# Routed rows that carry their destination, weight and self factor, in a kernel of token choice, retention and a routed feed-forward

## The chip, the cores and the metric

The kernel runs on 1 core of a Trainium2 chip. The metric is the device time in microseconds of one execution; several runs are made and their median is compared. Engines are named as in the profile: PE is TensorE, DVE is VectorE, ACT is ScalarE, POOL is GpSimd, SP is SyncE (here it only issues transfers).

## The reference

The input x has 128 rows of 256 tokens of 128 numbers. Of each block of 128 tokens the 16 with the highest scores are kept, so 4096 tokens are left, 32 in each of the 128 rows. They go through a retention with 8 heads and then through a feed-forward with 8 experts, of which each token uses two. Cut to what matters:

```python
scores = einsum('bsd,d->bs', x, W[0]) + b[0]
h = x at the top 16 tokens of each block of 128
n = layernorm(h)
h = h + silu(n @ W_G + group_norm(retention(n))) @ W_O
z = layernorm(h)                               # hn2 in the kernel
xn = layernorm(z) * ln_g + ln_b
top_p, top_i = top_k(softmax(xn @ Wg), 2)
conf = top_p / sum(top_p)
o = gelu(xn @ W1[e] + b1[e]) @ W2[e] + b2[e]   # for the two experts e
out = h + layernorm(z + sum(conf * o)) * out_g + out_b
```

## The kernel before

The program writes each engine's instructions out by hand and orders them by semaphores; no scheduler moves anything. What follows names lines as the profile does.

**First stage.** SP loads x in 16 chunks of 1 MB; VectorE, GpSimd and ScalarE make the scores; VectorE selects, and GpSimd gathers the selected tokens with indirect transfers (L394) into hsel. Weights are prepared beside it, by small operations of VectorE (L670 to L696), and the small weights are loaded on ScalarE's queue.

**Mix stage.** The 4096 tokens are 32 tiles of 128, in 8 groups (G) of 4 tiles (GT). In step i of the pipeline (`mix_schedule`, i from -2 to 10, the middle ones a loop) each engine works on several groups at different depths. VectorE finds the two experts of each token and their rank among the rows of the expert (L862), forms the row numbers (L866, L867), and ScalarE writes xhat, the normalised input of the experts, into xrow (L574). GpSimd then scatters the 8 tiles of routed rows of a group to a DRAM buffer `routed`, ordered by expert (L402). A row has XW = 130 numbers: 128 of xhat, the token number, and the choice, 0 or 1. ScalarE also stores hn2, the normalised h (L586 to L588).

**Slot stage.** The rows of the experts are worked off in 71 slots of 128 rows, each of one expert. A table, made on VectorE, gives each slot's first row and expert. `repeat` writes the first 4 slots out, then a loop with 4 slots a turn, then the rest. For a slot, SP loads 128 rows into xin (L356), PE transposes them (L1151), ACT scales them by ln_g and ln_b into xT (L609), VectorE copies the expert's W1 to w1_now two slots ahead (L943, with the expert's number read from the table by its sequencer, L942), PE multiplies (L1159), ACT makes the gelu (L617), and PE multiplies by W2 (L1171), after a matmul that puts the bias b2 of the expert into PSUM, as three bf16 parts (L1169). VectorE casts the token number and choice of the rows to integers (L953, ids) and copies the result out of PSUM (L957, yslot). GpSimd adds the two integers (L452, dest) and scatters the rows to a DRAM buffer `pairs`, at 2 x token + choice (L461).

VectorE's order in a slot is: ids, table read, w1_now, yslot. GpSimd's is: wait for yslot, dest of the slot after, scatter.

**Last stage.** For each group SP loads the pairs (L364, two groups ahead); ACT multiplies the first choice by its weight (L636), GpSimd the second (L474), VectorE adds them and hn2 (L970, L972), takes the statistics (L744, L747, L977), GpSimd raises the variance to the power -1/2 (L382), VectorE makes minus mean times that (L755), ACT normalises (L649), GpSimd multiplies by out_g (L487), VectorE adds h with out_b (L982), SP stores (L369). The weights conf of the two choices are made once, on VectorE and ACT between the mix and the slots.

## Time and profile before

| | us |
|---|---|
| median of 3 runs | 519.52 (518.69 to 520.95) |
| span of the profiled execution | 515.9 |
| PE, DVE, ACT, POOL busy in it | 301.5, 292.2, 250.8, 269.9 |
| first stage, about | 0 to 75 |
| mix stage, about | 75 to 290 |
| slot stage, about | 296 to 459 |
| last stage, about | 459 to 516 |

Busy times are sums over the whole span, and the stages have different limits, so the stretches of the rows below say more than the totals. A row of the timeline gives the start, the duration, engine, line and operation, what it writes and reads, and in brackets for how long the engine had been idle and what released it. Ends of matmuls are modelled; the starts are what to measure by.

### The profile page before, as it was taken

What the parts mean: (1) busy time and instruction counts of PE and PEld (TensorE: products, weight loads), DVE (VectorE), ACT (ScalarE), POOL (GpSimd) and SP (SyncE); (2) the same over time, 40 slices, a digit from 0 to 9 for tenths busy, and PEclk for the clock granted to TensorE, in tenths of its full rate; (3) what the DMA queues carried; (4) which work ended last, traced back from release to release, by engine and by line L of the source; (5) the groups of instructions that cost most, each with busy time, mean ns of one, the idle gap of its engine ahead of it and who ended that gap; (6) DMA issues with size and microseconds to landing.
All of it is one profiled execution on the core that took longest, in us unless ns stands there. A gap on an engine that the chain in (4) does not pass through costs nothing.

```text
span 515.9 us, 10995 instructions
## 1 busy us (share of the span) xinstructions
PE 301.5 (58%) x2520; PEld 251.8 (49%) x2521; DVE 292.2 (57%) x1333; ACT 250.8 (49%) x718; POOL 269.9 (52%) x311
## 2 busy tenths in 40 slices
PE   0000249771867768774331299999999999930000
PEld 0000125451745646654230299999999999920000
DVE  0998896847387787765425433333333333307882
ACT  0370133341655755451430277766776777624551
POOL 3433523088238558646775345555555465545653
PEclk9999987876788789665555599999999999975555
DMA  6978790011001001000011212222121222127211
GB/s 251 342 300 314 283 309 15 9 34 50 2 1 41 15 26 37 22 28 31 26 42 62 68 47 56 58 58 61 52 62 54 56 62 61 47 82 216 91 50 51
DMA packets 35161, 44.81 MB, mean 87 GB/s; under 512 B 5632, under 2 KB 29357, under 8 KB 33087
## 3 DMA queue, kind: packets, MB, share of 16 engines
q1 hardware_dynamic: 28080, 33.39, 19.7%
q0 software_dynamic: 5344, 10.57, 6.3%
q10 hardware_dynamic: 1710, 0.57, 0.5%
q8 instruction: 9, 0.15, 0.1%
q14 instruction: 18, 0.14, 0.1%
HBM read 33.34 MB, written 11.62 MB: 87 GB/s over the span
## 4 chain that ended last, share of the span: by engine, by line
PE 36%; DVE 17%; POOL 17%; issue 13%; DMA 7%; ACT 4%; DVEq 3%; SPq 1%; POOLq 0%; ACTq 0%
PE pscore L1171 15%; PE bank L1159 13%; DVE xring L716 7%; POOL routed L402 5%; POOL hsel L394 5%; POOL rstd L382 3%; PE pscore L1169 2%; PE bank L1014 2%; DVE prob L777 2%; DMA xring<-x 2%; DMA routed<-xrow,pos 2%; PE bank L1151 2%; DMA hsel<-x,index 1%; DVE stats L744 1%; POOL normw L427 1%
## 5 line engine op out<-in xcount | busy, mean ns | idle before, releaser
L461 POOL DMA_INDIRECT pairs<-yslot,dest x71 | 77.1, 1085 | 39.5 <-issue 37.4
L617 ACT ACTIVATE hid<-bank,w_now 128x128 f32<-128x128 f32 x284 | 80.9, 368 | 28.6 <-PE bank L1159 28.6
L1171 PE MATMUL pscore<-w_s,hid 128*128 x568 | 82.3, 288 | 0.0
L1159 PE MATMUL bank<-xT,w_now 128*128 128x128 f32 x568 | 76.9, 280 | 0.0
L402 POOL DMA_INDIRECT routed<-xrow,pos x64 | 62.8, 982 | 22.5 <-issue 17.5
L1171 PEld LDWEIGHTS pscore<-w_s,hid 128*128 128x128 f32 x568 | 68.8, 191 | 4.7
L1159 PEld LDWEIGHTS bank<-xT,w_now 128*128 128x128 f32 x568 | 70.7, 196 | 0.0
L716 DVE CUSTOM_DVE_ANT_0 xring<-xring,tokw 128x128 f32<-128x128 f32 x208 | 55.3, 330 | 11.7 <-DMA xring<-x 11.7
L943 DVE COPY w_now<-w_s 128x516 f32 x71 | 30.5, 429 | 45.3 <-issue 45.3
L382 POOL TENSOR_TENSOR rstd<-var,halves 128x4 f32<-128x4 f32 (+1 forms) x24 | 30.6, 1275 | 40.5 <-DVE var L879 23.9
L957 DVE COPY yslot<-pscore 128x128 f32<-128x128 f32 x71 | 20.7, 291 | 51.6 <-PE pscore L1171 51.6
L609 ACT ACTIVATE xT<-bank,lnb,lng 128x128 f32<-128x128 f32 x71 | 32.5, 457 | 28.5 <-PE bank L1151 28.5
L394 POOL DMA_INDIRECT hsel<-x,index x32 | 31.5, 984 | 22.3 <-DVE index L739 13.3
L777 DVE TENSOR_TENSOR prob<-pscore,cst 128x1024 f32<-128x1024 f32 x32 | 37.6, 1215 | 4.6 <-PE pscore L1020 4.4
L452 POOL TENSOR_TENSOR dest<-ids 128x1 uint32<-128x1 uint32 x71 | 12.9, 182 | 39.6 <-DVE ids L953 38.2
L539 ACT ACTIVATE ln<-hsel,nm,rstd 128x128 f32<-128x128 f32 (+1 forms) x32 | 13.2, 483 | 36.9 <-DVE nm L755 36.9
L427 POOL TENSOR_TENSOR normw<-normed,gnw 128x512 f32<-128x512 f32 x8 | 10.1, 1266 | 37.4 <-DVE normed L790 37.4
L1014 PE MATMUL bank<-cst,xhat 128*128 128x128 f32 x32 | 8.5, 416 | 34.9 <-ACT xhat L582 34.9
L1009 PE MATMUL bank<-cst,spread 128*128 128x16 f32 x4 | 1.0, 323 | 44.0 <-DVE spread L735 44.0
L1151 PE MATMUL bank<-cst,xin 128*128 128x128 f32 x71 | 19.9, 280 | 11.7 <-DMA xin<-routed 11.7
L1020 PE MATMUL pscore<-qeo,kT 32*128 32x256 f32 x256 | 19.9, 428 | 11.4 <-DVE prob L777 9.6
L1030 PE MATMUL bank<-prob,vpad 128*32 128x128 f32 x512 | 23.6, 338 | 1.8 <-issue 1.8
(171 smaller groups left out, 603.3 us busy)
## 6 DMA issues: line engine op xcount, KB each, us to landing
xring<-x SPq DMA_DIRECT2D x16, 1024.0 KB, 7.6
xin<-routed SPq DMA_DIRECT2D x71, 65.0 KB, 1.8
w_s<-L_ffn_W SPq DMA_DIRECT2D x16, 256.0 KB, 6.3
xring<-pairs SPq DMA_DIRECT2D x8, 512.0 KB, 4.9
out<-prob SPq DMA_DIRECT2D x8, 256.0 KB, 2.3
pairs<-yslot,dest POOLq DMA_INDIRECT x71, 2.4
routed<-xrow,pos POOLq DMA_INDIRECT x64, 2.3
cst<-consts SPq DMA_DIRECT2D x1, 712.0 KB, 12.8
```

Of the source, the lines that this page charges most:

```text
L382: return nc.gpsimd.tensor_tensor(dst, base, halves[:, 0:base.shape[1]], ALU.pow)
L394: nc.gpsimd.indirect_dma_start(out=hsel[:, t, :], out_offset=None, in_=x_tokens, in_offset=bass.IndirectOffsetOnAxis(ap=index[:, t:t + 1], ...
L402: nc.gpsimd.indirect_dma_start(out=routed, out_offset=bass.IndirectOffsetOnAxis(ap=pos[:, n:n + 1], axis=0), in_=xrow[:, choice, t, :], in ...
L461: nc.gpsimd.indirect_dma_start(out=pairs, out_offset=bass.IndirectOffsetOnAxis(ap=dest[:, u:u + 1], axis=0), in_=yslot[:, u, :], in_offset ...
L609: nc.scalar.activation(xT[:, u % 2, :], bank[u % 2][:, 0:P], ACT.Identity, scale=lng[:, 0:1], bias=lnb[:, 0:1]).then_inc(s_xTc, 1)
L617: nc.scalar.activation(hid[:, u % 2, c, :], bank[2 + u % 2][:, c * P:(c + 1) * P], ACT.Gelu_apprx_tanh, bias=w1_now[:, u % 2, HID + c:HID ...
L716: last = nc.vector.tensor_tensor_reduce(out=row, in0=row, in1=tokw[:, :], scale=1.0, scalar=0.0, op0=ALU.mult, op1=ALU.add, accum_out=scor ...
L777: nc.vector.tensor_tensor(prob[:, t, :, :].rearrange("p (j i) n -> p j (i n)", i=2), pscore[:, :, t % 2, :], decay, ALU.mult).then_inc(s_p ...
L943: nc.vector.tensor_copy(w1_now[:, u % 2, :], w1_s[:, ds(e, 1), :].rearrange("p a b -> p (a b)")).then_inc(s_w1, 1)
L1151: pe.transpose(bank[u % 2][:, 0:P], xin[:, u, 0:D], ident).then_inc(s_xt, 1)
L1159: last = pe.matmul(bank[2 + u % 2][:, c * P:(c + 1) * P], w1_now[:, u % 2, c * P:(c + 1) * P], xT[:, u % 2, :], start=True, stop=True)
L1171: last = pe.matmul(dst, hid[:, u % 2, c, :], w2_s[:, ds(e, 1), c, :].rearrange("p a d -> p (a d)"), start=False, stop=(c == HC - 1))
```

## The change

A routed row grows to 131 numbers: 128 of xhat, the destination in `pairs` as an integer, the weight conf of the choice, and a self factor, by which xhat times the factor is the row's part of hn2 (zero for the second choice). ACT makes the tanh of half the difference of the two logits, from which VectorE forms the two weights; GpSimd forms the self factor by two products of 128x4. hn2 is no longer stored. In a slot, VectorE forms `own` = xhat x self + b2 x conf two slots ahead, and the write of yslot becomes down x conf + own, read from PSUM; the bias matmul, ids and dest go. For this, b2 is loaded broadcast to all partitions (512 KB in place of 4 KB). The slots are unrolled by 8, with 8 buffers of xin and yslot, and GpSimd's part is written out for all 71 slots. A slot's load now waits for the scatter of the slot 8 before it. Tokens are numbered so that a partition's part of a group in `pairs` is one run of 4 KB instead of four of 1 KB. In the last stage SP issues all 8 loads at once; VectorE adds the two halves, takes the statistics, and closes a group with two passes of four fused operations: (sum - mean) x out_g, then times the root plus h. GpSimd only makes the root; ACT does nothing. All groups are written out, the sum of group g+1 ahead of the closing of group g.

```diff
-XW = D + 2
+XW = D + 3
+DEST, CONF, SELF = D, D + 1, D + 2
+UNROLL = 8
...
-    c[:, C_TOKEN:C_TOKEN + GT] = 2 * (P * np.arange(GT) + s)
+    c[:, C_TOKEN:C_TOKEN + GT] = 2 * (GT * s + np.arange(GT))
...
-    pair_groups = pairs.rearrange("(g j p k) d -> g p j k d", j=GT, p=P, k=2)
+    pair_groups = pairs.rearrange("(g p j k) d -> g p j k d", j=GT, p=P, k=2)
...
+        b2_rows = sb("b2_rows", [P, E, D])
...
             def load_slot(i, u):
-                s = i * 4 + u
+                s = i * UNROLL + u
                 row = sp.value_load(table[0:1, ds(s, 1)], min_val=0, max_val=E * REGION)
-                if exists(s - 4, SLOTS):
-                    sp.wait_ge(s_xt, s - 3)
-                    sp.wait_ge(s_ids, s - 3)
+                if exists(s - UNROLL, SLOTS):
+                    sp.wait_ge(s_pairs[u], i * 16)
                 sp.dma_start(xin[:, u, :], routed[ds(row, P), :]).then_inc(s_xin[u], 16)
-            repeat(sp, load_slot, SLOTS, 4)
-            for u in range(4):
-                sp.wait_ge(s_pairs[u], 16 * len(range(u, SLOTS, 4)))
+            repeat(sp, load_slot, SLOTS, UNROLL)
             for g in range(G):
-                if g >= 2:
-                    sp.wait_ge(s_load[g % 2], 16 * (g // 2))
-                sp.dma_start(ypair[:, g, :, :, :], pair_groups[g]).then_inc(s_load[g % 2], 16)
-            def store(i, odd):
-                g = i * 2 + odd
+                sp.dma_start(ypair[:, g, :, :, :], pair_groups[g]).then_inc(s_load[g], 16)
...
+                    nc.gpsimd.tensor_tensor(self_part[:, :], rstd2, rstd3, ALU.mult).then_inc(s_selfp, 1)
+                    pool.wait_ge(s_selfp, i - 1)
+                    nc.gpsimd.tensor_tensor(self_scale[:, ds((i - 2) * GT, GT)], self_part[:, :], var3, ALU.mult).then_inc(s_self, 1)
...
-            def scatter_slot(i, u):
-                s = i * 4 + u
-                pool.wait_ge(s_dest, s + 1)
-                pool.wait_ge(s_y, s + 1)
-                n, _, v = ahead(i, u, 1, 4)
-                if exists(n, SLOTS):
-                    place(n, v)
+            for n in range(SLOTS):
+                u = n % UNROLL
+                pool.wait_ge(s_y, n + 1)
                 nc.gpsimd.indirect_dma_start(
-                    out=pairs, out_offset=bass.IndirectOffsetOnAxis(ap=dest[:, u:u + 1], axis=0),
+                    out=pairs, out_offset=bass.IndirectOffsetOnAxis(ap=xin_dest[:, u, DEST:DEST + 1], axis=0),
                     in_=yslot[:, u, :], in_offset=None,
...
+            def root(g):
                 pool.wait_ge(s_stat3, g + 1)
-                power(rstd4[:, odd, :], var4[:, odd, :]).then_inc(s_rs4, 1)
...
+                power(rstd4[:, g % 2, :], var4[:, g % 2, :]).then_inc(s_rs4, 1)
+            for g in range(G):
+                root(g)
...
-                     (b1_rows[:, :], b1.rearrange("e (c p) -> (e c) p", p=P)), (bias[0:E, :], b2), (bias[E:E + 1, :], gn_b.unsqueeze(0))]
+                     (b1_rows[:, :], b1.rearrange("e (c p) -> (e c) p", p=P)), (b2_rows[:, :, :], b2.partition_broadcast(P)), (bias[:, :], gn_b.unsqueeze(0))]
...
+                    act.wait_ge(s_gap, i - 2)
+                    if here(i - 4):
+                        act.wait_ge(s_pos, (i - 3) * 5)
+                    nc.scalar.activation(gap_tanh[:, :], gap[:, :], ACT.Tanh, scale=0.5).then_inc(s_gapth, 1)
...
-                if here(i - 2):
-                    for j in range(GT):
-                        nc.scalar.activation(hn2[:, ds((i - 2) * GT + j, 1), :].rearrange("p a d -> p (a d)"), hsel_g(i - 2, j),
-                                             ACT.Identity, scale=rstd2[:, j:j + 1], bias=nm2[:, j:j + 1]).then_inc(s_hn2, 1)
...
-                    nc.vector.tensor_copy(top12[:, ds((i - 3) * GT, GT), :], topg[:, :, 0:2]).then_inc(s_tc, 1)
+                    if here(i - 4):
+                        dve.wait_ge(s_gapth, i - 3)
+                    nc.vector.tensor_tensor(gap[:, :], topg[:, :, 1], topg[:, :, 0], ALU.subtract).then_inc(s_gap, 1)
...
-                    nc.vector.tensor_scalar(xrow[:, :, :, D], xrow[:, :, :, D], 2.0 * GN, None, ALU.add).then_inc(s_pos, 1)
+                    nc.vector.tensor_scalar(xrow_dest, xrow_dest, 2.0 * GN, None, ALU.add).then_inc(s_pos, 1)
+                    dve.wait_ge(s_gapth, i - 2)
+                    nc.vector.tensor_scalar(xrow[:, 0, :, CONF], gap_tanh[:, :], -0.5, 0.5, ALU.mult, ALU.add).then_inc(s_pos, 1)
+                    nc.vector.tensor_scalar(xrow[:, 1, :, CONF], gap_tanh[:, :], 0.5, 0.5, ALU.mult, ALU.add).then_inc(s_pos, 1)
+                    dve.wait_ge(s_self, i - 2)
+                    nc.vector.tensor_copy(xrow[:, 0, :, SELF], self_scale[:, ds((i - 3) * GT, GT)]).then_inc(s_pos, 1)
                     nc.vector.tensor_copy(pos[:, :], posf[:, :, :].rearrange("p k t -> p (k t)")).then_inc(s_pos, 1)
...
-            dve.wait_ge(s_tc, G)
-            nc.vector.tensor_tensor(gap[:, :], top12[:, :, 1], top12[:, :, 0], ALU.subtract).then_inc(s_rt, 1)
-            dve.wait_ge(s_e2, 1)
-            nc.vector.tensor_scalar(esum[:, :], e2[:, :], 1.0, None, ALU.add).then_inc(s_rt, 1)
-            dve.wait_ge(s_rt, 2)
-            nc.vector.reciprocal(conf12[:, :, 0], esum[:, :]).then_inc(s_rt, 1)
-            dve.wait_ge(s_rt, 3)
-            nc.vector.tensor_tensor(conf12[:, :, 1], conf12[:, :, 0], e2[:, :], ALU.mult).then_inc(s_rt, 1)
-            dve.wait_ge(s_rt, 4)
-            dve.wait_ge(s_hn2, TILES)
+            dve.wait_ge(s_xhat, G)
...
-            def first_weights(n, u):
+            def prepare_slot(n, i, u):
                 e = dve.value_load(table[0:1, ds(n + P, 1)], min_val=0, max_val=E - 1)
                 nc.vector.tensor_copy(w1_now[:, u % 2, :], w1_s[:, ds(e, 1), :].rearrange("p a b -> p (a b)")).then_inc(s_w1, 1)
+                dve.wait_ge(s_xin[u], (i + 1) * 16)
+                nc.vector.tensor_scalar(own_bias[:, u % 2, :], b2_rows[:, ds(e, 1), :].rearrange("p a d -> p (a d)"),
+                                        xin[:, u, CONF:CONF + 1], None, ALU.mult)
+                dve.drain()
+                nc.vector.scalar_tensor_tensor(out=own[:, u % 4, :], in0=xin[:, u, 0:D], scalar=xin[:, u, SELF:SELF + 1],
+                                               in1=own_bias[:, u % 2, :], op0=ALU.mult, op1=ALU.add)
             def slot(i, u):
-                s = i * 4 + u
-                if exists(s - 4, SLOTS):
-                    dve.wait_ge(s_pairs[u], i * 16)
-                n, _, v = ahead(i, u, 2, 4)
+                s = i * UNROLL + u
+                n, ni, v = ahead(i, u, 2, UNROLL)
                 if exists(n, SLOTS):
                     dve.wait_ge(s_hid, (s + 1) * HC)
-                dve.wait_ge(s_xin[u], (i + 1) * 16)
-                nc.vector.tensor_copy(ids[:, u, :], xin[:, u, D:XW]).then_inc(s_ids, 1)
-                if exists(n, SLOTS):
-                    first_weights(n, v)
+                    prepare_slot(n, ni, v)
                 dve.wait_ge(s_down, s + 1)
-                nc.vector.tensor_copy(yslot[:, u, :], down[u % 2][:, 0:D]).then_inc(s_y, 1)
+                nc.vector.scalar_tensor_tensor(out=yslot[:, u, :], in0=down[u % 2][:, 0:D], scalar=xin[:, u, CONF:CONF + 1],
+                                               in1=own[:, u % 4, :], op0=ALU.mult, op1=ALU.add).then_inc(s_y, 1)
             dve.wait_ge(s_wbig, 16 * 2 * E)
-            first_weights(0, 0)
-            first_weights(1, 1)
-            repeat(dve, slot, SLOTS, 4)
-            def sum_up(n, i, odd):
-                dve.wait_ge(s_weigh1, n + 1)
-                dve.wait_ge(s_weigh2, n + 1)
-                if exists(n - 2, G):
-                    dve.wait_ge(s_norm4, n - 1)
-                nc.vector.tensor_tensor(both[odd][:, :, :], weighed1[odd][:, :, :], weighed2[odd][:, :, :], ALU.add).then_inc(s_both, 1)
+            prepare_slot(0, 0, 0)
+            prepare_slot(1, 0, 1)
+            dve.drain()
+            repeat(dve, slot, SLOTS, UNROLL)
...
+            def sum_up(g):
+                dve.wait_ge(s_load[g], 16)
+                nc.vector.tensor_tensor(acc[g % 2][:, :, :], ypair[:, g, :, 0, :], ypair[:, g, :, 1, :], ALU.add)
...
+            def close(g):
+                dve.wait_ge(s_rs4, g + 1)
+                for j in range(GT):
+                    nc.vector.scalar_tensor_tensor(out=centred[g % 2][:, j, :], in0=acc[g % 2][:, j, :], scalar=meanvar3[g % 2][:, j, 0:1],
+                                                   in1=outg[:, :], op0=ALU.subtract, op1=ALU.mult)
                 dve.drain()
...
+                if g >= 2:
+                    dve.wait_ge(s_out[g % 2], 16 * (g // 2))
+                for j in range(GT):
+                    last = nc.vector.scalar_tensor_tensor(out=yo[:, g % 2, j, :], in0=centred[g % 2][:, j, :], scalar=rstd4[:, g % 2, j:j + 1],
+                                                          in1=hsel[:, g * GT + j, :], op0=ALU.mult, op1=ALU.add)
+                last.then_inc(s_fin, 1)
...
-                pe.matmul(dst, ones3[:, :], bias_parts[:, ds(e, 1), :].rearrange("p a d -> p (a d)"), start=True, stop=False)
                 for c in range(HC):
                     last = pe.matmul(dst, hid[:, u % 2, c, :], w2_s[:, ds(e, 1), c, :].rearrange("p a d -> p (a d)"),
-                                     start=False, stop=(c == HC - 1))
+                                     start=(c == 0), stop=(c == HC - 1))
```

VectorE's order in a slot of the loop, before (`table` is the read of the expert's number by its sequencer, w_now the copy w1_now, pscore the PSUM bank of the result):

```order
L953 CAST ids<-xin 128x2 [waits s_xin1,s_hid]
L942 ISA
L942 TENSOR_LOAD table
L942 ISA x2
L943 ISA
L943 COPY w_now<-w_s 128x516
L957 COPY yslot<-pscore 128x128 [waits s_down]
```

VectorE's order in a slot, after:

```order
L858 TENSOR_LOAD table [waits s_hid]
L858 ISA x2
L859 ISA
L859 COPY w_now<-w_s 128x516
L861 ISA [waits s_xin3]
L861 TENSOR_SCALAR own_bias<-b_rows,xin 128x128
L864 SCALAR_TENSOR_TENSOR own<-xin,own_bias 128x128
L874 SCALAR_TENSOR_TENSOR yslot<-pscore,xin,own 128x128 [waits s_down]
```

The cast of ids is gone from the front of the slot, and two operations on 128x128 stand between the copy of the weights and yslot.

VectorE's order in the mix, after the rank of a group's rows, before:

```order
L858 TENSOR_TENSOR before<-before,chosen_sum 128x8
L859 TENSOR_TENSOR rank_pick<-pick,rank 128x64
L862 TENSOR_REDUCE posf<-rank_pick 128x8
L865 ISA
L866 TENSOR_SCALAR xrow<-xrow 128x8 [waits s_scattered]
L867 CAST pos<-posf 128x8
```

and after:

```order
L787 TENSOR_SCALAR xrow<-xrow 128x8 [waits s_scattered]
L789 TENSOR_SCALAR xrow<-gap_tanh 128x4 [waits s_gap_tanh]
L790 TENSOR_SCALAR xrow<-gap_tanh 128x4
L792 ISA [waits s_self_scale]
L792 COPY xrow<-self_scale 128x4
L793 CAST pos<-posf 128x8
```

Three small operations and two waits have come between the two rows.

VectorE's order for one group in the last stage, before (prob holds the output, normed and actT sums):

```order
L982 TENSOR_TENSOR prob<-gate,hsel 128x512
L990 ISA
L755 SCALAR_TENSOR_TENSOR nm<-meanvar,rstd 128x4 [waits s_rs4]
L966 REGISTER_ALU
L970 TENSOR_TENSOR actT<-retT,yfin 128x512 [waits s_norm4,s_weigh2,s_weigh1]
L972 ISA
L972 TENSOR_TENSOR normed<-actT,hn 128x512
L744 BN_STATS stats<-normed 128x6 x4
L747 BN_AGGR meanvar<-stats 128x2 x4
L977 TENSOR_SCALAR var<-meanvar 128x4
```

and after:

```order
L885 TENSOR_TENSOR normed<-xring 128x512 [waits s_load5]
L663 BN_STATS stats<-normed 128x6 x4
L666 BN_AGGR meanvar<-stats 128x2 x4
L888 TENSOR_SCALAR var<-meanvar 128x4
L893 SCALAR_TENSOR_TENSOR act_s<-ln,meanvar,outg 128x128 [waits s_rs4]
L893 SCALAR_TENSOR_TENSOR act_s<-ln,meanvar,outg 128x128 x3
L899 SCALAR_TENSOR_TENSOR prob<-act_s,rstd,hsel 128x128 [waits s_out0]
L899 SCALAR_TENSOR_TENSOR prob<-act_s,rstd,hsel 128x128 x3
```

One of the two additions is gone with its waits for the weighing on ACT and GpSimd, and the normalisation, the product with out_g and the last addition stand on VectorE as eight fused operations.

## Rows read from the trace of the kernel before

**Rows 1.** Chain that ended last, shares of the span by line (page, part 4).

```profile
PE pscore L1171 15%; PE bank L1159 13%; DVE xring L716 7%; POOL routed L402 5%; POOL hsel L394 5%; POOL rstd L382 3%; PE pscore L1169 2%; PE bank L1014 2%; DVE prob L777 2%; DMA xring<-x 2%; DMA routed<-xrow,pos 2%; PE bank L1151 2%; DMA hsel<-x,index 1%; DVE stats L744 1%; POOL normw L427 1%
```

**Rows 2.** Busy us (x) of PE, PEld, DVE, ACT, POOL; clock, DMA share, GB/s.

```profile
300.00:400.00 100.00, 100.00 (x802) 91.55 (x801) 37.36 (x133) 70.92 (x223) 56.32 (x90) 1.00 0.21 57
...
457.00:480.00 23.00, 0.00 (x0) 0.00 (x0) 12.04 (x37) 8.19 (x24) 11.17 (x10) 0.53 0.64 194
...
480.00:500.00 20.00, 0.00 (x0) 0.00 (x0) 16.90 (x47) 10.92 (x32) 11.99 (x12) 0.50 0.18 53
```

**Rows 3.** Timeline: start, duration, engine, line, [idle <-releaser]; two slots on TensorE.

```profile
349.80 0.23 PE L1169 MATMUL pscore<-bias_parts,ones 3*128 x1
...
349.95 1.16 PE L1171 MATMUL pscore<-w_s,hid 128*128 x8
...
351.05 1.06 PE L1159 MATMUL bank<-xT,w_now 128*128 128x128 f32 x8
...
352.04 0.23 PE L1169 MATMUL pscore<-bias_parts,ones 3*128 x1
...
352.20 1.05 PE L1171 MATMUL pscore<-w_s,hid 128*128 x7
```

**Rows 4.** Same view, VectorE and GpSimd; last: VectorE sequencer's table read.

```profile
348.90 0.29 DVE L957 COPY yslot<-pscore 128x128 f32<-128x128 f32 x1 [0.77 <-PE pscore L1171]
...
349.11 0.16 DVE L953 CAST ids<-xin 128x2 uint32<-128x2 f32 x1
...
349.42 0.18 POOL L452 TENSOR_TENSOR dest<-ids 128x1 uint32<-128x1 uint32 x1 [0.35 <-DVE ids L953]
...
349.93 0.43 DVE L943 COPY w_now<-w_s 128x516 f32 x1 [0.66 <-issue]
...
350.13 1.09 POOL L461 DMA_INDIRECT pairs<-yslot,dest  x1 [0.53 <-issue]
...
351.14 0.29 DVE L957 COPY yslot<-pscore 128x128 f32<-128x128 f32 x1 [0.79 <-PE pscore L1171]
...
L942 DVEq TENSOR_LOAD <-table x71: 300/305/555, 288.6 to 450.4; - x71
```

**Rows 5.** Timeline, first stage: VectorE's small forms beside a GpSimd gather.

```profile
39.50 0.29 DVE L726 TENSOR_SCALAR score<-score,tokb 128x128 f32<-128x128 f32 x1
...
43.39 0.29 DVE L670 SCALAR_TENSOR_TENSOR wvg<-vmean,wvg 128x128 f32<-128x128 f32 x1
...
43.47 1.27 POOL L394 DMA_INDIRECT hsel<-x,index  x1 [13.30 <-DVE index L739]
...
43.60 0.22 DVE L673 TENSOR_SCALAR wo_s<-wo_s 128x128 f32<-128x128 f32 x1
...
44.29 0.46 DVE L679 CAST bias_mid<-bias_rest 9x128 bf16<-9x128 f32 x1
```

**Rows 6.** Timeline, last stage.

```profile
463.33 1.28 ACT L636 ACTIVATE th<-xring,conf 128x128 f32<-128x128 f32 x4 [9.01 <-DMA xring<-pairs]
...
487.63 0.69 DVE L972 TENSOR_TENSOR ln<-lnT,hn 128x512 f32<-128x512 f32 x1 [0.20 <-issue]
...
488.40 0.87 DVE L744 BATCH_NORM_STATS2 stats<-ln 128x6 f32<-128x128 f32 x4
...
489.80 0.17 DVE L977 TENSOR_SCALAR var<-meanvar 128x4 f32<-128x4 f32 x1
...
509.78 0.69 DVE L982 TENSOR_TENSOR prob<-gate,hsel 128x512 f32<-128x512 f32 x1 [3.06 <-POOL gate L487]
```

**Rows 7.** Timeline, mix stage.

```profile
167.38 0.18 DVE L866 TENSOR_SCALAR xrow<-xrow 128x8 f32<-128x8 f32 x1 [0.17 <-issue]
...
167.47 0.16 DVE L867 CAST pos<-posf 128x8 uint32<-128x8 f32 x1
...
171.80 1.27 POOL L427 TENSOR_TENSOR normw<-normed,gnw 128x512 f32<-128x512 f32 x1 [4.27 <-DVE normed L790]
...
264.38 0.20 POOL L418 TENSOR_TENSOR nm<-rstd,minus 128x8 f32<-128x8 f32 x1
```

177 lines of the change are left out of this document (51 added, 126 removed).

## The prediction

> **What bounds the kernel now.** I read the chain of work that ended last, then the busy time by stretch, then the order of events inside each stretch. The chain is led by the two big matmul groups of the slot stage, L1171 and L1159 [rows 1]. In 300 to 400 us TensorE is busy for all 100 us at a granted clock of 1.00 (the upper of its two levels, 2.4 GHz), while VectorE is busy 37.36 and ScalarE 70.92 [rows 2]: there a change is worth what it takes off TensorE's row of work, as long as no other engine needs as long as TensorE per slot. In 480 to 500 us TensorE does nothing and VectorE is busy 16.90 of 20 [rows 2]: the last stage is a chain of VectorE, GpSimd and ScalarE with VectorE nearly full. So I price each slot and each last group from their own rows.
>
> **Slot stage, what goes.** TensorE's period is the distance of two equal rows: the bias matmul L1169 starts at 349.80 and again at 352.04, the next L1171 rows at 349.95 and 352.20, so 2.25 us a slot [rows 3]. The bias matmul is recorded with 0.23 us, but the eight L1171 behind it start 0.15 to 0.16 after it [rows 3]; the row of work gets shorter by that start-to-start step, not by the modelled duration. 71 slots x 0.155 = 11.0 us, and a slot takes 2.25 - 0.155 = 2.09 on TensorE. Nothing else there changes.
>
> **Slot stage, what VectorE gets.** It must now fit into 2.09 us. Before, from one write of yslot (348.90) to the copy of the weights (349.93) it is 1.03 us, with the cast of ids between them and the table read of 0.305 us in VectorE's sequencer; the copy is 0.43 us, and the next yslot waits 0.79 us for TensorE [rows 4]. After, the cast goes, own_bias and own are put behind the copy, and yslot becomes a fused multiply and add. Yslot to copy: not under 0.82 (the 1.03 less the 0.21 between yslot and ids, an estimate), not over 1.03; I take 0.93. The copy 0.43, of which 0.37 until the next may start. own_bias is a tensor_scalar on 128x128 with a column as its scalar: the row like it is L726 with 0.29; the bound below is L673 with 0.22, whose scalar is a constant [rows 5]. Then a drain, and own, a scalar_tensor_tensor on 128x128: 0.29 in L670 [rows 5]; I give 0.35 with the drain. Sum 0.93 + 0.37 + 0.29 + 0.35 = 1.94, and some 0.05 for a loop's edge, which comes less often at an unroll of 8: about 2.0 against 2.09. It is bounded by 1.75 (all lower ends) and 2.15 (1.03 and 0.15 for the drain). So TensorE stays the bound by 0.1 us, a thin cover; each 0.1 us by which VectorE's cycle exceeds 2.09 costs 7.1 us.
>
> GpSimd loses the addition of dest and a wait, so its scatter may start earlier after yslot. SP loads a slot once the scatter of eight slots earlier has landed, about 8 x 2.1 us back, and a load is a small part of that: nothing. The tail of the scatters may shorten by a few tenths, which I count as nothing.
>
> **Last stage.** Before, it runs from the first weighing (463.33) to the end of the last addition (509.78 + 0.69 = 510.47): 47.1 us for 8 groups, 5.9 a group, including hand-overs to GpSimd and ScalarE [rows 6]. After, VectorE does nearly all of it. The part up to the variance is there before: L972 starts at 487.63, L744 at 488.40, L977 at 489.80 and ends at 489.97 [rows 6], 2.34; starts overlap their predecessors, so 2.28 as a pitch. It stands again with one addition (of the two loaded halves) in place of L972's, while L970 goes. Closing a group is eight scalar_tensor_tensor on 128x128 with a drain between the fours. No trace row has four in a row: at a pitch of 0.22 (0.29 less the overlap of successive rows) it is 1.8, at their full 0.29 it is 2.4 [rows 5]; I take 2.15, nearer the full duration since there are two SBUF inputs. 8 x (2.28 + 2.15) = 35.4, so 47.1 - 35.4 = -11.7 us, between -9.5 and -14.5. What hides the rest: the sum of group g+1 stands ahead of the closing of g, so GpSimd's root has 2.1 us on VectorE's side to hide in; uncovered at the end alone. The eight loads of 512 KB together are 4.2 MB, 21.6 us at the 194 GB/s of 457 to 480 us [rows 2], so one comes every 2.7 us against 4.43 of VectorE: hidden behind the first. Issuing them all at once therefore earns nothing by itself; what earns is the shorter work.
>
> **Mix stage.** VectorE gets per group two waits, two confidences and one copy of the self factor, small operations that start 0.09 us apart, as L866 (167.38) and L867 (167.47) do [rows 7]: 5 x 0.09 = 0.45 us. They stand ahead of the group variances and the normalised rows for which GpSimd waits, 4.27 us idle in L427 [rows 7], so the delay is passed on where VectorE is the late one. I count half of the eight groups, 1.8 us (0 to 3.6). Two more small products and a wait on GpSimd, of 0.20 each as L418 [rows 7], come onto the path once where the root is late: 0.5. ScalarE's four stores of hn2 go, but it waits for TensorE behind them: nothing. The tanh is one small operation and the wait for it lies well before the values are written. The 512 KB of broadcast bias rows load beside x in the first stage; VectorE's scores are the bound there, 0 to +0.5, taken as 0. The router's end goes from a stretch in which the last scatters are under way: 0. Together +2.3 (0 to +4).
>
> **Sum.** -11.0 - 11.7 + 2.3 = -20.4 us. The profiled execution's span is 515.9, so 495.5; the median of the runs, 519.52, lies 3.6 above the span, so **499.1 us**, 3.9% below before. About 0.5% (2.6 us) is what a measurement here can tell from no change.
>
> **Rivals.**
>
> *A, VectorE becomes the bound of a slot.* GpSimd's scatter holds up some VectorE operations: L679, a small cast that starts at 44.29, 0.82 after a DMA instruction of GpSimd that runs 43.47 to 44.74, lasts 0.46 and ends with it [rows 5]. Before, the weights' copy starts 0.20 ahead of the scatter (349.93 against 350.13) and is done soon after [rows 4]. After, the scatter starts some 0.5 after yslot's end, as 0.53 after dest [rows 4], so about 0.8 after yslot's start, and takes 1.09 [rows 4]; if own_bias is the operation that is held until its end, own_bias ends at 0.8 + 1.09 = 1.89, and with own and the edge a slot takes 1.89 + 0.35 + 0.05 = 2.29 (2.15 to 2.55 with the scatter 0.15 earlier or 0.25 later). At 2.29 that is 0.20 x 71 = +14: **513 us** (503 to 532). For it: the thin cover, the place. Against it: L726's 0.29 beside L673's 0.22 looks like an operation at the slower rate, and L673 itself started 0.13 after GpSimd's DMA without any delay [rows 5]. Chance 0.25.
>
> *B, slower: the copy of the weights is held for the whole scatter.* If the scatter, now without dest, starts before the copy and keeps it out, the copy ends between 1.89 (as the scatter does) and 2.32 (a whole copy behind it), and own_bias, own and the edge, 0.69, follow: 2.58 to 3.0; at 2.7 it is 0.61 x 71 = +43: **542 us**. It decides the sign from a cycle of 2.38 on (20.4 / 71 = 0.29 over 2.09). For it: the copy is expected 0.93 after yslot's start and the scatter 0.8, so the scatter may well be first. Against it: L673 and the start of L679's DMA show that the first half of such an instruction keeps nobody out [rows 5]; a copy that starts just behind the scatter's start would be through before the held part. Chance 0.10. The Trainium skill ("SBUF — State Buffer", section "Who interferes with whom") has the rule of which this would be the strict form: whichever of the two issues first has the shared ports for its whole instruction, and the other blocks entirely. L679 agrees with it and L673, undelayed inside the same instruction, does not [rows 5]. By the rule as it stands the sum would be this rival's; by L673's row it is the forecast's.
>
> *C, the last stage is hidden or paid differently:* the full 0.29 for each fused operation and GpSimd's root late in each group by 0.5 give back 2 + 4 us, **505 us**, which is the forecast's upper end. A case of its own is that the stage gains nothing, VectorE's new work standing where the hand-overs stood, and the mix costs its full 4: 512.5. Chance 0.05.
>
> **How the numbers follow.** The forecast has 0.60 with its own range 494 to 505. A is faster by over 0.5% (below 516.9) for 0.19 of its 0.25, within 0.5% for 0.04 and slower for 0.02; B is slower for 0.09 and the same for 0.01; C is faster for 0.03 and the same for 0.02. So faster 0.82, same 0.07, slower 0.11. The range takes in the forecast and the lower and middle part of A, 494 to 515, and leaves out B and A's upper part.
>
> **What will show it.** The distance of L1171's first rows in 350 us: 2.09 if right, 2.15 to 2.55 for A with VectorE's yslot starting without a wait for TensorE and own_bias far over 0.3, over 2.55 for B with w_now at over 0.8. The last stage from the first addition to the last closing: 35 to 36 us with VectorE without gaps; 8 closings of over 2.4 would show the term wrong. The mix: L790's line at most 0.5 later per group. The forecast is wrong as a whole if VectorE's cycle in a slot exceeds TensorE's.

## The result, and the profile after

The changed kernel takes 493.33 us (median of 4 runs, 491.38 to 494.16) against 519.11 us for the kernel before on the same chip: a ratio of 0.951, 95% interval 0.948 to 0.954. The span of the profiled execution is 491.2 us against 515.9. The direction was right, and none of the three rivals was the outcome; the size was not right. 499.1 was forecast, and the time lies just under the lower end of the stated range, 494 to 515.

The stages, told by the starts and ends of the same rows in both traces, in us:

| stretch | before | after | difference |
|---|---|---|---|
| start to the first scatter of the last group | 278.85 | 282.20 | +3.35 |
| first to end of last scatter of that group | 9.97 | 14.35 | +4.38 |
| to the first L1159 (after: L1064) | 5.39 | 5.76 | +0.37 |
| first of these to the start of the last yslot | 161.60 | 143.30 | -18.30 |
| to the first operation of the last stage | 7.52 | 6.68 | -0.84 |
| last stage, to the end of VectorE's last row | 47.14 | 36.14 | -11.00 |
| to the end of the span | 5.43 | 2.77 | -2.66 |
| span | 515.9 | 491.2 | -24.7 |

The chain of work that ended last, shares of the span by line, in the changed kernel (before: [rows 1]):

```profile
PE bank L1064 12%; PE pscore L1075 12%; DVE xring L635 7%; POOL routed L378 6%; POOL hsel L370 5%; DVE prob L696 3%; DVE stats L663 2%; PE bank L919 2%; DMA routed<-xrow,pos 2%; DMA xring<-x 2%; PE bank L1056 2%; DVE prob L899 1%; POOL rstd L358 1%; DVE meanvar L666 1%; DMA hsel<-x,index 1%
```

The bias matmul has left the chain, and VectorE's share of the chain has grown from 17% to 25%. Next, by stretch of time: busy time of PE, its weight loads, DVE, ACT, POOL, then granted clock, DMA share and GB/s (before: [rows 2]):

```profile
300.00:400.00 100.00, 98.40 (x823) 95.53 (x824) 61.59 (x195) 76.43 (x246) 48.94 (x47) 0.97 0.24 65
...
470.00:491.00 21.00, 0.00 (x0) 0.00 (x0) 17.32 (x73) 0.00 (x0) 4.16 (x4) 0.50 0.22 63
```

In 300 to 400 us TensorE still hardly rests (98.40 of 100), but VectorE's busy time went from 37 to 62, and in the last stage VectorE has 17.32 of 21 us.

A slot of the changed kernel where nothing disturbs it, and the start of the next, as a timeline (start, duration, engine, line; before: [rows 3, 4]):

```profile
434.57 1.06 PE L1064 MATMUL bank<-xT,w_now 128*128 128x128 f32 x8
...
435.36 0.97 PEld L1075 LDWEIGHTS pscore<-w_s,hid 128*128 128x128 f32 x8
435.46 1.06 PE L1075 MATMUL pscore<-w_s,hid 128*128 x8
...
435.68 0.43 DVE L859 COPY w_now<-w_s 128x516 f32 x1 [0.66 <-issue]
435.79 1.17 POOL L432 DMA_INDIRECT pairs<-yslot,xin  x1 [0.82 <-DVE yslot L874]
436.02 0.28 DVE L861 TENSOR_SCALAR own_bias<-b_rows,xin 128x128 f32 x1
...
436.36 0.27 PE L1056 MATMUL bank<-cst,xin 128*128 128x128 f32 x1
...
436.38 0.35 DVE L864 SCALAR_TENSOR_TENSOR own<-xin,own_bias 128x128 f32<-128x128 f32 x1
436.47 0.72 PE L1064 MATMUL bank<-xT,w_now 128*128 128x128 f32 x5
436.64 0.34 DVE L874 SCALAR_TENSOR_TENSOR yslot<-pscore,xin,own 128x128 f32<-128x128 f32 x1
```

From one L1064 (434.57) to the next (436.47) it is 1.90 us, not the 2.09 of the forecast. The rows show where it is: L1064 to L1075 is 0.89 and L1075 to L1056 0.90, where [rows 3] have 0.99 from L1159 to the bias matmul. The first weight load of L1075 (engine PEld, 435.36) starts 0.1 ahead of its matmul. VectorE's yslot starts 0.26 after own (436.38, 436.64) without a wait.

The last stage (before: [rows 6]):

```profile
452.29 0.69 DVE L885 TENSOR_TENSOR ln<-xring 128x512 f32<-128x512 f32 x1 [6.33 <-DMA xring<-pairs]
...
459.04 0.69 DVE L885 TENSOR_TENSOR ln<-xring 128x512 f32<-128x512 f32 x1
...
461.28 1.13 DVE L893 SCALAR_TENSOR_TENSOR pre<-normed,meanvar,outg 128x128 f32<-128x128 f32 x4
...
462.49 1.14 DVE L899 SCALAR_TENSOR_TENSOR prob<-pre,rstd,hsel 128x128 f32<-128x128 f32 x4
463.54 0.68 DVE L885 TENSOR_TENSOR normed<-xring 128x512 f32<-128x512 f32 x1
...
487.29 1.14 DVE L899 SCALAR_TENSOR_TENSOR prob<-pre,rstd,hsel 128x128 f32<-128x128 f32 x4
```

A group takes 4.50 us (459.04 to 463.54). The four operations of L893 (461.28) start 1.21 before those of L899 (462.49), these 1.05 before the next L885: 2.26 for a closing, where 2.15 was taken.

The scatters of the last group of routed rows, with the eight additions of out_b to hsel (L852, in the kernel before L936):

```profile
285.79 4.88 DVE L852 TENSOR_TENSOR hsel<-hsel,outb 128x512 f32<-128x512 f32 x8
285.98 5.52 POOL L378 DMA_INDIRECT routed<-xrow,pos  x1 [0.30 <-issue]
```

One scatter takes 5.52 us, from 0.19 us after the first addition's start to 0.8 after the last one's end. The other scatters of the group take 0.95 or 0.96. The same place before has no such row:

```profile
283.51 5.07 DVE L936 TENSOR_TENSOR hsel<-hsel,outb 128x512 f32<-128x512 f32 x8
283.90 1.14 POOL L402 DMA_INDIRECT routed<-xrow,pos  x1 [0.30 <-issue]
```

And the end of the two programs: GpSimd's last instruction is a drain. The rows of the view of one line give durations (least, median, most, ns) and the starts. Before, then after; SP's branch follows its wait for the last store:

```profile
L103 POOLq DRAIN  x1: 7191/7191/7191, 508.4 to 508.4; - x1
...
L103 SPq COMPARE_BRANCH  x1: 38/38/38, 512.9 to 512.9; - x1
```

```profile
L92 POOLq DRAIN  x1: 6972/6972/6972, 484.0 to 484.0; - x1
...
L92 SPq COMPARE_BRANCH  x1: 38/38/38, 490.8 to 490.8; - x1
```

Before, the drain ends at 515.6, 2.7 us after SP is through; after, it ends at 490.9, about when SP is. In both it ends 5.9 us behind the end of GpSimd's last operation (L487 at 509.74 before, L358 at 485.03 after).

### The profile page after: what moved, and what is told of

Its sections match the earlier page's. It is cut to its first block, busy times and chain, and to the rows that moved or that the text cites. A ratio compares the mean times of both kernels' runs of the same rounds, so it can differ in the third digit from the quotient of the medians.

```text
span 491.2 us, 10220 instructions
## 1 busy us (share of the span) xinstructions
PE 280.5 (57%) x2449; PEld 240.4 (49%) x2450; DVE 322.4 (66%) x1465; ACT 213.9 (44%) x629; POOL 244.4 (50%) x240
## 4 chain that ended last, share of the span: by engine, by line
PE 32%; DVE 25%; POOL 15%; issue 12%; DMA 7%; DVEq 6%; ACT 3%; SPq 1%; ACTq 0%; POOLq 0%
PE bank L1064 12%; PE pscore L1075 12%; DVE xring L635 7%; POOL routed L378 6%; POOL hsel L370 5%; DVE prob L696 3%; DVE stats L663 2%; PE bank L919 2%; DMA routed<-xrow,pos 2%; DMA xring<-x 2%; PE bank L1056 2%; DVE prob L899 1%; POOL rstd L358 1%; DVE meanvar L666 1%; DMA hsel<-x,index 1%
## 5 line engine op out<-in xcount | busy, mean ns | idle before, releaser
L432 POOL DMA_INDIRECT pairs<-yslot,xin x71 | 75.3, 1061 | 75.8 <-DVE yslot L874 73.4
L378 POOL DMA_INDIRECT routed<-xrow,pos x64 | 68.0, 1062 | 22.4 <-issue 17.8
L1075 PE MATMUL pscore<-w_s,hid 128*128 x568 | 78.1, 280 | 0.4 <-DVE yslot L874 0.4
L1064 PE MATMUL bank<-xT,w_now 128*128 128x128 f32 x568 | 77.1, 280 | 0.0
L1064 PEld LDWEIGHTS bank<-xT,w_now 128*128 128x128 f32 x568 | 70.4, 195 | 1.4 <-ACT hid L564 1.0
L1075 PEld LDWEIGHTS pscore<-w_s,hid 128*128 128x128 f32 x568 | 68.9, 191 | 2.7 <-issue 0.8
L635 DVE CUSTOM_DVE_ANT_0 xring<-xring,tokw 128x128 f32<-128x128 f32 x208 | 55.3, 333 | 11.8 <-DMA xring<-x 11.7
L358 POOL TENSOR_TENSOR rstd<-var,halves 128x4 f32<-128x4 f32 (+1 forms) x24 | 30.3, 1262 | 64.7 <-DVE var L888 28.6
L556 ACT ACTIVATE xT<-bank,lnb,lng 128x128 f32<-128x128 f32 x71 | 33.0, 465 | 22.1 <-PE bank L1056 21.4
L1056 PE MATMUL bank<-cst,xin 128*128 128x128 f32 x71 | 20.1, 284 | 16.2 <-DMA xin<-routed 16.2
L864 DVE SCALAR_TENSOR_TENSOR own<-xin,own_bias 128x128 f32<-128x128 f32 x71 | 25.0, 352 | 6.5 <-issue 1.6
L925 PE MATMUL pscore<-qeo,kT 32*128 32x256 f32 x256 | 21.7, 459 | 11.4 <-DVE prob L696 9.6
L861 DVE TENSOR_SCALAR own_bias<-b_rows,xin 128x128 f32 x71 | 21.1, 297 | 8.5 <-DMA xin<-routed 8.5
L874 DVE SCALAR_TENSOR_TENSOR yslot<-pscore,xin,own 128x128 f32<-128x128 f32 x71 | 24.6, 346 | 2.9 <-PE pscore L1075 2.6
```

The source lines that it names most:

```text
L358: return nc.gpsimd.tensor_tensor(dst, base, halves[:, 0:base.shape[1]], ALU.pow)
L378: nc.gpsimd.indirect_dma_start(out=routed, out_offset=bass.IndirectOffsetOnAxis(ap=pos[:, n:n + 1], axis=0), in_=xrow[:, choice, t, :], in ...
L432: nc.gpsimd.indirect_dma_start(out=pairs, out_offset=bass.IndirectOffsetOnAxis(ap=xin_dest[:, u, DEST:DEST + 1], axis=0), in_=yslot[:, u, ...
L556: nc.scalar.activation(xT[:, u % 2, :], bank[u % 2][:, 0:P], ACT.Identity, scale=lng[:, 0:1], bias=lnb[:, 0:1]).then_inc(s_xTc, 1)
L635: last = nc.vector.tensor_tensor_reduce(out=row, in0=row, in1=tokw[:, :], scale=1.0, scalar=0.0, op0=ALU.mult, op1=ALU.add, accum_out=scor ...
L1056: pe.transpose(bank[u % 2][:, 0:P], xin[:, u, 0:D], ident).then_inc(s_xt, 1)
```

## The experiments

Each run was timed beside the kernel before on its chip, which took 517.7 to 517.9 us there. The changed kernel was timed on the chip of the result alone, where the kernel before took 519.11, so a difference of 2 us or less to its 493.33 says little; the rows of the traces decide there. In every trace the slot's period is the distance of the first W1 matmuls of neighbouring slots. Its mean over the 70 distances (the slow first ones included) is 2.255 before and 1.996 after.

**What the bias matmul costs a slot.**

e1, the kernel before without its bias matmul:

```diff
-                pe.matmul(dst, ones3[:, :], bias_parts[:, ds(e, 1), :].rearrange("p a d -> p (a d)"), start=True, stop=False)
...
-                                     start=False, stop=(c == HC - 1))
+                                     start=(c == 0), stop=(c == HC - 1))
```

> The kernel before without its bias matmul L1169 (b2 is left out of the result); nothing else changes. Theory W (the small bf16 matmul costs TensorE more than its own start-to-start step, because the weight loads on both sides of it are no longer hidden: in the kernel before the eight matmuls L1159 take 0.99 us to the next start and the eight L1171 also 0.99, in the changed kernel 0.89 each): a slot falls from 2.25 to 1.89 us and the time by about 71 x 0.36 = 25 us. Rival S (only the 0.155 us step is the matmul's, the rest comes from the shorter TensorE programs of the changed kernel, unrolled by 8): a slot of 2.09 and 11 us less.

506.73 us against 517.74 (ratio 0.979, interval 0.971 to 0.986): 11 us less, as rival S has it. But the slots are not of 2.09. The start of the first W1 matmul of four slots in a row:

```profile
349.81 1.06 PE L1159 MATMUL bank<-xT,w_now 128*128 128x128 f32 x8
...
351.73 1.13 PE L1159 MATMUL bank<-xT,w_now 128*128 128x128 f32 x8
...
354.14 1.15 PE L1159 MATMUL bank<-xT,w_now 128*128 128x128 f32 x8
...
356.32 0.95 PE L1159 MATMUL bank<-xT,w_now 128*128 128x128 f32 x7
```

The periods are 1.92, 2.41 and 2.18, the one before is 1.90, and this pattern of four repeats with each turn of the loop, which has four slots. Where no loop edge is near, the slot has theory W's 1.89; a turn of the loop is longer by 0.83 us, nearly all of it in the two slots at its edge (2.41 + 2.17 + 1.90 + 1.93 against 4 x 1.895). So both theories had half: without the bias a slot is worth 0.36 us less, and the edges, which at 2.25 us a slot cost nothing, take 0.21 of that back. That the 11 us agree with the forecast's term is an accident.

e2, e3 and e9 put a matmul back into the changed kernel, ahead of the four of W2, whose first then adds to it (start=False):

```diff
+                pe.matmul(dst, ones3[:, :], bias_parts[:, 0, :], start=True, stop=False)     # e2: 3 rows, bf16
+                pe.matmul(dst, ones1[:, :], bias[:, :], start=True, stop=False)              # e3: 1 row, fp32
+                pe.matmul(dst, ones[:, :], earlier[:, :], start=True, stop=False)            # e9: 128 rows, bf16
```

> The changed kernel with a bf16 matmul of 3x128 rows put back ahead of the four W2 matmuls (it adds the gn bias, so the result differs); all else as changed. Theory W: an undisturbed slot goes from 1.89 back to 2.25 us; over 71 slots, whose mean is 2.00 now since VectorE's cycle and the loop's edges take part, 16 to 20 us more. Rival S: undisturbed slots of 2.05, 5 to 11 us more.

510.02 us, 16.7 more than the changed kernel, and from the third slot to the last but one the period is 2.24 or 2.25 again.

```profile
350.59 1.16 PE L1076 MATMUL pscore<-w_s,hid 128*128 x8
...
351.58 0.27 PE L1056 MATMUL bank<-cst,xin 128*128 128x128 f32 x1
...
351.69 1.06 PE L1064 MATMUL bank<-xT,w_now 128*128 128x128 f32 x8
...
352.68 0.09 PEld L1074 LDWEIGHTS pscore<-bias_parts,ones 3*128 3x128 bf16 x1
352.68 0.22 PE L1074 MATMUL pscore<-bias_parts,ones 3*128 3x128 bf16 x1
...
352.84 0.38 PE L1076 MATMUL pscore<-w_s,hid 128*128 x1
```

L1064 to L1074 is 0.99, L1074 to L1076 0.16, L1076 to L1056 0.99. The weight load of L1074 (the row of PEld) starts with its matmul, not 0.1 us ahead of it as the one of L1075 in the undisturbed slot above.

> The changed kernel with the same extra bias matmul, but in fp32 with one row (1x128, no bf16 parts; the result differs in the same way). Every fp32 matmul of 128x128 stands in the trace as two passes of 0.111 us. If the loss of theory W comes from the change of type between neighbours, this one costs 0.22 and a slot takes 2.11 us; if any matmul on few rows breaks the hiding of weight loads, 0.42 and 2.3 us; rival S gives 0.16 to 0.22, 2.05 to 2.11.

528.75 us, and 2.50 a slot: more than any of the theories gave.

```profile
350.64 1.06 PE L1066 MATMUL bank<-xT,w_now 128*128 128x128 f32 x8
351.63 0.48 PE L1076 MATMUL pscore<-bias,ones 1*128 1x128 f32 x2
352.04 1.16 PE L1078 MATMUL pscore<-w_s,hid 128*128 x8
353.04 0.27 PE L1058 MATMUL bank<-cst,xin 128*128 128x128 f32 x1
```

Here the few-row matmul itself takes 0.41 in its two passes, and both rows of eight take 0.99 to 1.00. So the change of type is not what costs.

> The changed kernel with one extra bf16 matmul of 128x128 rows ahead of the four W2 matmuls (constant tiles, so the result differs); against the 3-row one of e2, which gave 2.25 us a slot, and the 1-row fp32 one of e3, which gave 2.50. Theory W2 (a matmul on few rows among ones on 128 rows has no weight load hidden on either side, 0.1 us each; neither the type nor the matmul itself costs that): a slot of 1.95 to 2.0 us where it is undisturbed, and the time 2 to 8 us above the changed kernel. Rival T (the change of type between bf16 and fp32 costs it): a slot of 2.2 to 2.25 and 16 us more.

495.49 us, 2.2 more than the changed kernel, and undisturbed slots of 2.00 to 2.01.

```profile
350.17 1.06 PE L1064 MATMUL bank<-xT,w_now 128*128 128x128 f32 x8
351.06 0.22 PE L1074 MATMUL pscore<-earlier,ones 128*128 128x128 bf16 x1
351.12 1.11 PE L1076 MATMUL pscore<-w_s,hid 128*128 x8
352.07 0.27 PE L1056 MATMUL bank<-cst,xin 128*128 128x128 f32 x1
```

L1064 takes 0.89 to the next start, L1074 itself 0.06, L1076 0.95. The same arithmetic on 128 rows costs 0.11 us a slot where 3 rows cost 0.36. That settles W2 against T: what costs is a matmul on few rows among matmuls on 128 rows, 0.1 us on either side of it beyond its own step. The time of e9 grew by less than 71 x 0.11 = 7.8 us, since the longer period covers part of the loop's edges: the mean slot is 2.045 against 1.996.

**What makes the slots longer than 1.90.**

e4, without own_bias and own:

```diff
-                nc.vector.tensor_scalar(own_bias[:, u % 2, :], b2_rows[:, ds(e, 1), :].rearrange("p a d -> p (a d)"),
-                                        xin[:, u, CONF:CONF + 1], None, ALU.mult)
-                dve.drain()
-                nc.vector.scalar_tensor_tensor(out=own[:, u % 4, :], in0=xin[:, u, 0:D], scalar=xin[:, u, SELF:SELF + 1],
-                                               in1=own_bias[:, u % 2, :], op0=ALU.mult, op1=ALU.add)
...
+            nc.vector.memset(own[:, :, :], 0.0)
```

> The changed kernel without own_bias and own in the slots (own stays zero: b2 and the row's own part are left out of the result). VectorE's cycle falls by about 0.7 us, so it is no bound. If VectorE's thin cover causes the slots that are longer than 1.89 (the mean is 2.00), the mean falls to 1.89 to 1.93 and the time by 5 to 7 us; if they come from loop edges on TensorE, ScalarE or the loads, the mean stays at 1.97 to 2.00 and the time within 2 us.

493.32 us, a mean slot of 2.002: no change. VectorE, whose cover the forecast called thin, costs nothing at this period.

e10, TensorE's part of the slots written out (on top of e5, below):

```diff
-            repeat(pe, slot, SLOTS, UNROLL)
+            for s in range(SLOTS):
+                slot(s // UNROLL, s % UNROLL)
```

> The kernel of e5 with TensorE's part of the slots written out for all 71 (the other engines keep their loops of 8). Theory L (TensorE's sequencer, not VectorE, makes the slots at a loop's edge longer: 2.2 to 2.4 us and 2.2 instead of 1.89, some 0.7 for each of 8 edges; without the bias the kernel before shows the same at each of its 17 edges): the mean slot falls from 2.00 to 1.90 to 1.94 and the time by 4 to 6 us, to about 483.5. Rival: the edges of ScalarE's, VectorE's or SP's loops cause them, or code loading takes their place: within 2 us of e5.

483.26 us (481.72 to 485.24) against e5's 488.54 (487.32 to 489.89), and the mean slot is 1.920. Three starts across a place where the changed kernel has a loop's edge:

```profile
347.02 1.13 PE L1071 MATMUL bank<-xT,w_now 128*128 128x128 f32 x8
...
349.00 1.06 PE L1071 MATMUL bank<-xT,w_now 128*128 128x128 f32 x8
...
350.89 0.83 PE L1071 MATMUL bank<-xT,w_now 128*128 128x128 f32 x6
```

Periods of 1.98 and 1.89; at these places the changed kernel has 2.2 to 2.4 and 2.2. So most of the edges' cost was TensorE's own; some 0.1 us is left at each such place.

**The scatter of 5.5 us.**

e5 moves the additions behind the landing of the routed rows:

```diff
-            for g in range(G):                       # hsel += outb, after the table
...
+            first = [weights(n, n) for n in range(2)]
+            dve.wait_ge(s_scat, 16 * 2 * TILES)
+            for g in range(G):                       # hsel += outb
...
+            for n in range(2):
+                prepare_slot(n, 0, n, first[n])
```

> The changed kernel with the eight additions of out_b to hsel moved behind the landing of the last routed rows, and behind the copies of the first two slots' weights; the same work. Theory P (eight additions back to back on VectorE, each with two SBUF inputs, keep one scatter of GpSimd waiting: the scatter at 285.98 takes 5.52 us instead of 0.96 and ends soon after the last addition): no scatter of the last group takes over 1.3 us, the slots start 4 to 4.6 us earlier, and the time falls by as much, to about 489. Rival R (the scatter waits for room in its queue while the pads are being written): one scatter still takes over 5 us, and the time stays or grows by the additions' 4.9 us, 493 to 498.

488.54 us (ratio to before 0.943, interval 0.940 to 0.947), 4.8 below the changed kernel, and no scatter of the group over 1.17 us; the additions run from 293.62 on. Theory P holds, R falls.

e6 only shifts them:

```diff
+            for spare in (own_bias[:, 0, :], own_bias[:, 1, :], own[:, 0, :]):
+                nc.vector.memset(spare, 0.0)
+            dve.drain()
             for g in range(G):
```

> The changed kernel with three stores of zeros into unused tiles, some 0.4 us, ahead of the eight additions, so that these start inside a scatter and not 0.19 us before one. In the kernel before, the additions start 0.39 us before a scatter and it takes 1.14. If the place within the scatter decides who waits (phase), no scatter takes over 1.5 us and the time falls by about 4; if a row of additions always shuts the scatter out, the 5.5 us stay and the time is within 1 us.

489.12 us in one run, and all scatters at 0.96 or 0.97, beside the same row of additions:

```profile
286.87 5.08 DVE L855 TENSOR_TENSOR hsel<-hsel,outb 128x512 f32<-128x512 f32 x8 [0.43 <-issue]
287.42 0.97 POOL L378 DMA_INDIRECT routed<-xrow,pos  x1 [0.31 <-issue]
```

So the additions can keep a scatter out for as long as they last, and whether they do hangs on where they begin. It isn't a plain distance, though. Additions whose first began 0.19 to 0.21 ahead of the next scatter kept it out in all seven traces that have it, and so did one at 0.43 (e8, 5.29 us); 0.55 (e6) did not, but neither did 0.39 (before) nor 0.38 (e1). What decides between 0.38 and 0.43 stays open. The Trainium skill ("SBUF — State Buffer", section "Who interferes with whom") says that an instruction of VectorE with two inputs in SBUF contends with a GpSimd instruction that reads SBUF, through the shared read interface, and infers that a tensor_tensor does not stall GpSimd's descriptor generation, which needs the write interface. The first agrees with the 5.52 us here; the inference does not.

**The mix stage.**

e7 puts back what ScalarE no longer does, e8 takes out what VectorE, GpSimd and ScalarE do in addition:

```diff
+                    for j in range(GT):              # e7
+                        nc.scalar.activation(hn2[:, ds((i - 2) * GT + j, 1), :].rearrange("p a d -> p (a d)"), hsel_g(i - 2, j),
+                                             ACT.Identity, scale=rstd2[:, j:j + 1], bias=nm2[:, j:j + 1]).then_inc(s_hn2, 1)
...
-                    nc.scalar.activation(gap_tanh[:, :], gap[:, :], ACT.Tanh, scale=0.5).then_inc(s_gapth, 1)   # e8
...
-                    nc.vector.tensor_scalar(xrow[:, 0, :, CONF], gap_tanh[:, :], -0.5, 0.5, ALU.mult, ALU.add).then_inc(s_pos, 1)
-                    nc.vector.tensor_scalar(xrow[:, 1, :, CONF], gap_tanh[:, :], 0.5, 0.5, ALU.mult, ALU.add).then_inc(s_pos, 1)
-                    nc.vector.tensor_copy(xrow[:, 0, :, SELF], self_scale[:, ds((i - 3) * GT, GT)]).then_inc(s_pos, 1)
...
```

> The changed kernel with the four stores of hn2 on ScalarE put back into each mix step (nothing reads them); GpSimd waits for them as before. In the loop's steps a group takes 22.0 us instead of 20.4, and VectorE waits 3.85 us for TensorE's W_O product instead of 2.23 while TensorE's granted clock is 0.50 there. Theory C (without the stores TensorE finishes its first products early, then idles 1.4 and 1.7 us, and the clock falls just where its products are waited for): with the stores the clock in that stretch is 1.00 again and the loop's steps fall to 20.4 to 21 us, the last scatters start 1 to 4 us earlier. Theory V (VectorE's small operations make the step longer): steps of 22.0 as now.

493.36 us, with steps (from one normed, L709, to the next) of 22.05, 22.33 and 21.41 us: as without the stores, and in the stretches read below the granted clock is 0.51 and 0.50 in the first two of these steps. Theory C in this form falls: the stores do not bring the clock back.

> The changed kernel without the tanh, the two confidences, the self factor and their waits in the mix (weights and self factors are zero, so the slots do the same work on other numbers). Theory V: loop steps of 20.4 to 21 us and the last scatters some 3 us earlier. Theory C: the small operations are worth 0.3 to 0.5 us a step, and steps stay at 21.4 or more unless the clock's fall moves too.

490.24 us. The steps are 22.07, 22.02 and 21.24: theory V falls for the length of the steps. But the last group's first scatter starts 177.93 us after the first normed of its run, against 180.28 in the changed kernel, so the factors cost 2.35 us behind that point. Another 1.3 us lie ahead of it (the first normed is at 100.65 against 101.92), which no run explains.

e1's mix is the code of the kernel before, and yet its steps were 21.74, 20.40, 19.95, 19.16 where that had 20.47, 20.41, 19.96, 22.15. In each trace I read TensorE's granted clock from 6 to 11 us after a step's normed, where the transposes and W_O stand. Columns as above, the clock is the third number from the end. Before, the loop's second and fourth step; then the changed kernel, second and fourth; then e1, first and fourth:

```profile
176.72:181.72 5.00, 3.92 (x46) 3.48 (x45) 2.32 (x16) 3.86 (x10) 3.78 (x5) 1.00 0.16 53
217.09:222.09 5.00, 4.96 (x21) 4.15 (x21) 1.88 (x17) 2.24 (x5) 3.84 (x4) 0.50 0.16 55
```

```profile
179.05:184.05 5.00, 3.28 (x16) 2.97 (x15) 1.62 (x15) 4.08 (x10) 3.78 (x5) 0.50 0.16 54
222.83:227.83 5.00, 3.02 (x48) 2.41 (x51) 3.92 (x20) 0.75 (x3) 3.83 (x4) 1.00 0.17 55
```

```profile
156.35:161.35 5.00, 4.60 (x23) 4.23 (x22) 1.69 (x16) 4.14 (x10) 3.78 (x5) 0.51 0.16 53
218.44:223.44 5.00, 3.54 (x39) 2.64 (x36) 2.71 (x14) 2.13 (x5) 3.83 (x4) 1.00 0.16 55
```

Five us at 0.50 or 0.51 (the lower level, 1.2 GHz) go with steps of 22.15, 22.35 and 21.74; at 1.00 with 20.41, 18.44 and 19.16. Over the six traces so read, 24 steps, those at 0.50 to 0.52 are of 21.7 to 22.4 us, those at 0.92 and more of 18.3 to 20.8, and those at 0.66 to 0.82 lie between, 20.5 to 21.4.

e11 gives TensorE work in the wait ahead of the transposes:

```diff
+                    for _ in range(24):
+                        pe.matmul(ps_c[:, 0:P], ones[:, :], earlier[:, :], start=True, stop=True)
                     pe.wait_ge(s_act, i - 1)
```

> The kernel of e5 with 24 small bf16 matmuls (128x128, into a bank that is about to be overwritten) where TensorE waits 1.4 us for VectorE in each mix step, ahead of the transposes of act_s. Theory C2 (a mix step's length hangs on where TensorE's granted clock falls to 0.50: in the kernel without bias of e1, whose mix is the one before, the same steps took 21.7, 20.4, 20.0, 19.2 us instead of 20.5, 20.4, 20.0, 22.2): the clock stays at 1.00 through W_O, the loop's steps fall from 22.0 to 20 to 20.7 us and the time by 2 to 5 us. Rival: the steps are set by VectorE's and ScalarE's own rows: steps of 22 as in e5 or longer by the added matmuls.

The clock stays up there (the second step),

```profile
178.82:183.82 5.00, 4.40 (x60) 3.96 (x57) 2.33 (x16) 3.88 (x10) 3.78 (x5) 1.00 0.16 54
```

and the loop's steps are 20.81, 20.76 and 20.13 us, as theory C2 has it. But the time, 487.98 us, is 0.6 below e5's, within the spread: the step ahead of the loop took 30.89 instead of 28.57 us, and the last two 19.74 and 12.45 instead of 18.52 and 11.59. So the loop's steps go with the clock, over the 24 steps and by e11; as a gain for the mix it came to nothing, and why the other steps grew is not shown.

**The end.**

e12 adds a last small instruction on GpSimd:

```diff
             for g in range(G):
                 root(g)
+            pool.wait_ge(s_fin, G)
+            nc.gpsimd.tensor_tensor(self_part[:, :], rstd2, rstd3, ALU.mult).then_inc(s_selfp, 1)
```

> The changed kernel with one tiny product on GpSimd behind the last group's closing (its result is not used). GpSimd's program ends with a drain of some 7 us; before, it began at its last instruction behind the last root and ended 2.7 us after the last store had landed, now it ends with the store. Theory D (the drain of GpSimd's program can end the kernel): the time grows by 4 to 5 us. Rival: the drain costs nothing, and the time stays within 1 us.

496.03 us, 2.7 more. The drain now starts behind that instruction and ends at 493.7, where SP is through at 489.9:

```profile
L92 POOLq DRAIN  x1: 6133/6133/6133, 487.5 to 487.5; - x1
```

From VectorE's last row (end 487.50) to the span's end it is 6.4 us, against 2.77 in the changed kernel. Theory D holds. The tail grew by 3.64 us, less than was expected, since the drain took 6.13 us: it again ends 5.9 us behind GpSimd's last operation, which here is a short one (487.58 to 487.78).

## Why the prediction was wrong, point by point

**The bias matmul (-11.0 forecast, -18.3 measured for the slots): the step that failed.** The forecast took the start-to-start step of 0.155 us as all that goes and wrote that nothing else there changes. [rows 3] held the rest: 0.99 from L1159 at 351.05 to the bias matmul at 352.04 for eight passes which, undisturbed, take 0.89. The forecast counted the 0.99 as the work of L1159. e2, e3 and e9 show that 0.1 us on each side belongs to the few-row matmul, so 0.36 is what an undisturbed slot gains, 25 us in all. The second mistake went the other way: a sum by periods leaves out the loop's edges, which e1 shows at 0.83 us a turn as soon as the slot is short. The unroll from 4 to 8, which the forecast priced only as an edge of VectorE, about halves their cost: the mean slot is 2.10 in e1, 2.00 in the changed kernel, 1.92 in e10. Removing the matmul is thus worth 11 us with the old loop, and the change as a whole 18 for the slots.

**VectorE's cycle and rivals A and B.** The cycle was estimated at 2.0 (1.75 to 2.15) and fits into 1.90. B's mechanism did not occur: w_now has a mean of 0.432 us and a longest of 0.50. A's did, in 7 of the 71 slots:

```profile
353.49 0.98 POOL L432 DMA_INDIRECT pairs<-yslot,xin  x1 [0.94 <-DVE yslot L874]
...
354.15 0.37 DVE L861 TENSOR_SCALAR own_bias<-b_rows,xin 128x128 f32 x1
```

In these seven, own_bias starts 0.47 to 0.67 us into a scatter, takes 0.36 to 0.56 and ends 0.05 or 0.06 behind the scatter (354.52, 354.47); in 49 it starts up to 0.38 into one and takes 0.28, so the forecast's reading of [rows 5], that the first part of a scatter keeps nobody out, held here. Mostly the scatter starts late enough for that (435.79, 0.11 behind w_now in the slot shown, where A and B had it ahead of w_now). The sign named for A, a yslot that does not wait for TensorE, is there too (436.64), and proved nothing: e4 shows that VectorE, with these holds, costs nothing at this period. What did cost was elsewhere: the row of additions at the end of the mix. The forecast put that stretch at 0 ("The router's end goes from a stretch in which the last scatters are under way: 0") and does not name the additions. They are off the path, and the scatters that they kept waiting are on it.

**The last stage (-11.7, measured -11.0).** Right in mechanism and nearly in size: 4.50 a group instead of 4.43, with the loads behind the first and all roots but the last hidden.

**The mix (+2.3, measured +3.35).** e8 puts the factors at 2.35, which is the forecast's sum but not its place: the loop's four steps hold 0.6 of it, the step ahead of them 0.75, and the stretch behind the last normed 1.0. So the size was right in part by luck. The other 1.0 is no more than one and the same code can differ by (e1 starts its last group 1.6 us before the kernel before does); what makes it is not shown.

**Left out.** The stalled scatter, +4.4. The end of the kernel, -2.7: GpSimd's drain began 2.1 us before VectorE's end (508.4, 510.47) and now begins 4.4 before it (484.0, 488.43), so it no longer ends last. The tail from the last yslot to the first sum, -0.8. Summed, to -20.4 come -7.3 (slots), -2.7, -0.8, +0.7 (last stage), +1.1 (mix), +4.4 and +0.4 (to the first L1064): -24.6, the -24.7 of the spans but for rounding. Last, the forecast went from its span of 495.5 to a time by adding 3.6, the distance of a median from one profiled span; wherever a run's own span and time are both on record, they differ by 1.8 to 2.2. With 2.1 the same sum would have given 497.6. Errors of both signs hid each other: the range failed by 0.7 us while a single term was off by 7.

**A better version.** e10, the changed kernel with its additions behind the landed rows and TensorE's slots written out, takes 483.26 us, a ratio to before of 0.935 (interval 0.931 to 0.939); its span is 480.2 against the changed kernel's 491.2.

## What to carry to other kernels

Price a removed instruction by what its neighbours' rows become without it, not by its own step. The pitch of the neighbour's own passes tells it beforehand: in [rows 3] eight passes are recorded with 1.16 us and seven with 1.05, 0.11 a pass, so eight take 0.89, and the 0.99 up to the bias matmul is 0.1 too long. When a period is made shorter, look at what the longer one covered, here the loop's edges on the engine's own sequencer. And work "off the path" is free only if it takes nothing that the path's engine needs: name what stands beside it on the other engines.

## What the runs showed of the hardware that was not expected

- A matmul on 3 rows between matmuls on 128 rows costs 0.36 us a slot (e2) where one on 128 rows costs 0.11 (e9); in fp32 on 1 row it costs 0.61 (e3).
- The edge of a loop on TensorE's sequencer costs 0.83 us a turn at a slot of 1.9 us (e1) and nothing at one of 2.25 us (the kernel before).
- Eight additions on VectorE with both inputs in SBUF, back to back, made a GpSimd scatter take 5.3 to 5.5 us instead of 0.96 in eight traces, and did so or not depending on where they began; the rule is open.
- A tensor_scalar of VectorE that began 0.47 to 0.67 us into a scatter was held to its end; up to 0.38 into one it was not (the changed kernel).
- The drain at the end of GpSimd's program ends 5.9 us behind its last operation (before, after and e12), and can be the last thing that a kernel does.
- TensorE's granted clock falls to 0.50 at places in the mix that move from program to program with the same code, and a step of 20 us is longer or shorter by about 2 with it.
